# Six u buffers, K through ScalarE and VectorE, recurrence products on VectorE, token loads on GpSimd, first loads and units reordered

### Which function is being tuned?

```python
# x: (8, 4096, 1024); D = 1024, H = 1536
xn = layernorm(x)
# first branch: gated linear recurrence
gate = xn @ Wg.T                        # H wide: stage G
u = xn @ Wi.T                           # H wide: stage U
y = causal_conv4(u, conv_w) + conv_b    # per channel, 4 taps along time
ig = sigmoid(y @ lru_Wi.T + lru_bi)     # stage CI
rg = sigmoid(y @ lru_Wg.T + lru_bg)     # stage CG
alpha = exp(-8 * softplus(lam) * rg)
beta = sqrt(1 - alpha**2 + 1e-6)
h[t] = alpha[t] * h[t-1] + beta[t] * ig[t] * y[t]
a = (gelu(gate) * h) @ Wo.T             # stage O
# second branch: token-shifted channel mix
xr = mu_r * xn + (1 - mu_r) * shift(xn); xk = the same with mu_k
r = sigmoid(xr @ W_r.T)                 # stage R
k = square(relu(xk @ W_k.T))            # stage K
out = x + a + r * (k @ W_v.T)           # stage V
```

### What was edited?

- The u buffers become six (`NU = 6`), so U's eviction waits for the convolution of six channels before, not three.
- K: ScalarE evicts with Relu into the two scratch tiles, VectorE computes 0.5 r*r from there; before, VectorE evicted and ScalarE squared.
- The two products around the scan are on VectorE in all chunks; GpSimd has no arithmetic left.
- Tokens of the next chunk are loaded by GpSimd, not by ScalarE's queue. Each token tile's inverse deviation is computed by itself, ahead of the group's first chain, and its normalisation stands before `ig` instead of after the scans.
- At the start, the token tiles are alone on SyncE's queue; five first weights wait for token tiles; the identity and the vectors go through ScalarE's queue; the clearing of xn covers one column of each tile; the first halves of U's units 0 and 1 run between the transposes.
- At the end, the last O unit is added and stored in two halves.

```diff
-RING = 9
+RING, NU = 9, 6
...
-    u3 = sb("u3", [128, 3 * (T + 4)], BF16)
+    u6 = sb("u6", [128, NU * (T + 4)], BF16)
...
     def sync_program(e):
-        for t in range(2):
-            e.dma_start(xt_tile(0, t), xt_d.ap()[t * 128:(t + 1) * 128, :]).then_inc(s_xt[t], 16)
-        e.dma_start(cv_sb[:], cvec_d.ap()[:, :]).then_inc(s_cv, 16)
-        e.dma_start(iden_f[:], iden_d.ap()[:, :]).then_inc(s_id, 16)
-        for t in range(2, NT):
+        for t in range(NT):
             e.dma_start(xt_tile(0, t), xt_d.ap()[t * 128:(t + 1) * 128, :]).then_inc(s_xt[t], 16)
...
     def gpsimd_program(e):
+        def load_pair(c, k):
+
+            if k:
+                wait_normal(e, c, 2 * k - 1)
+            elif c > 1:
+                wait_normal(e, c - 1, NT - 1)
+            for t in (2 * k, 2 * k + 1):
+                e.dma_start(xt_tile(c, t),
+                            xt_d.ap()[c * T + t * 128:c * T + (t + 1) * 128, :]).then_inc(s_xg[t], 16)
+
+        behind = {0: 1, 2: 4, 3: 5, 4: 7}
+        pairs_at = {("G", 0): 0, ("CI", 7): 1, ("CI", 11): 2, ("K", 3): 3}
         for n, (stage, c, j) in enumerate(blocks):
             if is_first(n):
                 nm = W_OF[stage]
                 K = W_GEOM[nm][1]
+                if n in behind:
+                    e.wait_ge(s_xt[behind[n]], 16)
                 wait_slot_free(e, n)
                 e.dma_start(w_view(n, K), w_in[nm].ap()[j * 128:(j + 1) * 128, :]).then_inc(s_wc[n % RING], 16)
-
-        def xb(g):
-            e.wait_ge(s_ig, g + 1)
-            e.tensor_mul(tile(be3, g % 3), tile(be3, g % 3), tile(y_bf, g % NH)).then_inc(s_xbp, 1)
-
-        def gh(g):
-            e.wait_ge(s_scan, g + 1)
-            e.wait_ge(s_hc, g + 1)
-            e.tensor_mul(tile(gg_bf, g % NH), tile(gg_bf, g % NH), tile(be3, g % 3)).then_inc(s_ghp, 1)
-
-        for c in range(1, NC):
+            if c == 0 and (stage, j) in pairs_at:
+                load_pair(1, pairs_at[(stage, j)])
+        for c in range(2, NC):
             for k in range(4):
-                g = NH * c + 3 * k
-                xb(g)
-                xb(g + 1)
-                gh(g)
-                xb(g + 2)
-                gh(g + 1)
-                gh(g + 2)
+                load_pair(c, k)
 
 
...
         def normalise(c, t):
-            g = NT * c + t
-            e.wait_ge(s_rs, 2 * (g // 2) + 2)
+            e.wait_ge(s_rs, 2 * (NT * c + t + 1))
             if c:
                 e.wait_ge(s_mm, done("X", c - 1, t // 2))
             e.tensor_scalar(xnt[:, t * D:(t + 1) * D], xt_tile(c, t), mv[:, 2 * t:2 * t + 1],
...
-            if g < NH:
-                e.wait_ge(s_ig, g + 1)
-                e.tensor_mul(be, be, tile(y_bf, g % NH)).then_inc(s_xbv, 1)
+            e.wait_ge(s_ig, g + 1)
+            e.tensor_mul(be, be, tile(y_bf, g % NH)).then_inc(s_xb, 1)
 
         def scan(g):
             j = g % NH
             be = tile(be3, g % 3)
             e.wait_ge(s_al, g + 1)
-            wait_xb(e, g)
+            e.wait_ge(s_xb, g + 1)
             if g >= NH:
                 e.wait_ge(s_hc, g + 1 - NH)
             e.tensor_tensor_scan(be, tile(al3, g % 3), be, hc[:, j:j + 1], ALU.mult, ALU.add).then_inc(s_scan, 1)
             e.wait_ge(s_scan, g + 1)
             e.tensor_copy(hc[:, j:j + 1], be[:, T - 1:T]).then_inc(s_hc, 1)
-            if g < NH:
-                e.wait_ge(s_gg, g + 1)
-                e.tensor_mul(tile(gg_bf, j), tile(gg_bf, j), be).then_inc(s_ghv, 1)
-
-        def k_relu(c, j):
-            g = ND * c + j
-            e.wait_ge(s_mm, done("K", c, j))
-            if j < 2:
-                e.wait_ge(s_xk, ND * (c + 1))
-            else:
-                e.wait_ge(s_ka, g - 1)
-            e.tensor_scalar_max(tile(scr2, j % 2), psum[at[("K", c, j)] % 4][:, :], 0.0).then_inc(s_kr, 1)
+            e.wait_ge(s_gg, g + 1)
+            e.tensor_mul(tile(gg_bf, j), tile(gg_bf, j), be).then_inc(s_gh, 1)
+
+        def k_act(c, j):
+            r = tile(scr2, j % 2)
+            e.wait_ge(s_kr, ND * c + j + 1)
+            e.wait_ge(s_hx, c + 1)
+            e.scalar_tensor_tensor(xnd(j), r, 0.5, r, ALU.mult, ALU.mult).then_inc(s_ka, 1)
...
-        e.memset(xn[:], 0.0).then_inc(s_init, 1)
-        stats(0, 0)
-        stats(0, 1)
-        e.wait_ge(s_id, 16)
-        e.tensor_copy(iden[:], iden_f[:]).then_inc(s_ib, 1)
-        for k in range(4):
-            if k < 3:
-                stats(0, 2 * k + 2)
-                stats(0, 2 * k + 3)
-            normalise(0, 2 * k)
-            normalise(0, 2 * k + 1)
+        e.memset(xn[:, :].rearrange("p (j q) -> p j q", q=XP)[:, :, 1:2], 0.0).then_inc(s_init, 1)
+        for t in range(0, NT, 2):
+            stats(0, t)
+            stats(0, t + 1)
+            if t == 0:
+                e.wait_ge(s_id, 16)
+                e.tensor_copy(iden[:], iden_f[:]).then_inc(s_ib, 1)
+            normalise(0, t)
+            normalise(0, t + 1)
...
+                    normalise(c + 1, 2 * k)
+                    normalise(c + 1, 2 * k + 1)
                 ig(g)
                 if k == 3:
-                    k_relu(c, 1)
+                    k_act(c, 0)
                 ig(g + 1)
+                if k == 3:
+                    k_act(c, 1)
                 scan(g)
                 if k == 3:
-                    k_relu(c, 2)
+                    k_act(c, 2)
                 ig(g + 2)
                 scan(g + 1)
                 if k == 3:
-                    k_relu(c, 3)
+                    k_act(c, 3)
                 scan(g + 2)
-                if c + 1 < NC and k < 3:
-                    normalise(c + 1, 2 * k)
-                    normalise(c + 1, 2 * k + 1)
             for j in range(4, ND):
-                k_relu(c, j)
-            if c + 1 < NC:
-                normalise(c + 1, 6)
-                normalise(c + 1, 7)
+                k_act(c, j)
...
+                po = psum[at[("O", c, j)] % 4]
+                if c == NC - 1 and j == ND - 1:
+                    e.tensor_add(tile(res, j)[:, 0:HF], tile(res, j)[:, 0:HF], po[:, 0:HF]).then_inc(s_o, 1)
+                    e.wait_ge(s_mm, done("O", c, j) + 1)
+                    e.tensor_add(tile(res, j)[:, HF:T], tile(res, j)[:, HF:T], po[:, HF:T]).then_inc(s_o, 1)
+                else:
+                    e.tensor_add(tile(res, j), tile(res, j), po[:, :]).then_inc(s_o, 1)
...
-        def rstd_pair(c, k):
-            v = mv[:, :].rearrange("p (t two) -> p t two", two=2)[:, 2 * k:2 * k + 2, 1:2]
-            g = 4 * c + k
-            e.wait_ge(s_bn, 6 * (g + 1))
+        def inv_std(c, t):
+            v = mv[:, 2 * t + 1:2 * t + 2]
+            g = NT * c + t
+            e.wait_ge(s_bn, 3 * (g + 1))
             e.wait_ge(s_init, 2)
             if c:
-                e.wait_ge(s_rs, 2 * (g - 3))
-            e.activation(lnv[:, 2 * k:2 * k + 2], v, AF.Ln, bias=cb[:, 1:2]).then_inc(s_rs, 1)
+                e.wait_ge(s_rs, 2 * (g + 1 - NT))
+            e.activation(lnv[:, t:t + 1], v, AF.Ln, bias=cb[:, 1:2]).then_inc(s_rs, 1)
             e.wait_ge(s_rs, 2 * g + 1)
             if c:
-                e.wait_ge(s_nt, NT * (c - 1) + 2 * k + 2)
-            e.activation(rstd[:, 2 * k:2 * k + 2], lnv[:, 2 * k:2 * k + 2], AF.Exp, scale=-0.5).then_inc(s_rs, 1)
+                wait_normal(e, c - 1, t)
+            e.activation(rstd[:, t:t + 1], lnv[:, t:t + 1], AF.Exp, scale=-0.5).then_inc(s_rs, 1)
...
-        def load_xt(c, t):
-            if c > 1:
-                e.wait_ge(s_nt, NT * c + t - 1)
-            elif t >= 2:
-                e.wait_ge(s_nt, NT * c + t - 1)
-            e.dma_start(xt_tile(c, t), xt_d.ap()[c * T + t * 128:c * T + (t + 1) * 128, :]).then_inc(s_xt[t], 16)
...
-        def k_square(c, j):
-            e.wait_ge(s_kr, ND * c + j + 1)
-            e.wait_ge(s_hx, c + 1)
-            e.activation(xnd(j), tile(scr2, j % 2), AF.Square, scale=0.7071067811865476).then_inc(s_ka, 1)
...
+        e.dma_start(iden_f[:], iden_d.ap()[:, :]).then_inc(s_id, 16)
+        e.dma_start(cv_sb[:], cvec_d.ap()[:, :]).then_inc(s_cv, 16)
...
+        def k_relu(c, j):
+            g = ND * c + j
+            p = ps("K", c, j)
+            if j < 2:
+                e.wait_ge(s_xk, ND * (c + 1))
+            else:
+                e.wait_ge(s_ka, g - 1)
+            e.activation(tile(scr2, j % 2), p, AF.Relu).then_inc(s_kr, 1)
+
         for c in range(NC):
             for j in range(NH):
                 g = NH * c + j
                 p = ps("U", c, j)
-                if g >= 3:
-                    e.wait_ge(s_ho, g - 2)
-                e.activation(ud(g % 3, 3, T + 3), p, AF.Copy).then_inc(s_u, 1)
+                if g >= NU:
+                    e.wait_ge(s_ho, g + 1 - NU)
+                e.activation(ud(g % NU, 3, T + 3), p, AF.Copy).then_inc(s_u, 1)
...
                 e.activation(tile(gg_bf, j), ps("G", c, j), AF.Gelu).then_inc(s_gg, 1)
-                if c + 1 < NC and j == 1:
-                    load_xt(c + 1, 0)
```

(148 more changed lines are left out.)

### What does the profiler show before the change?

The page is one execution under the profiler, slowest core; times in us unless marked ns, Lnnn a source line. Parts: engine busy times, 40 slices in busy tenths (PEclk is TensorE's granted clock), DMA queues, the critical chain, the costliest instruction groups (busy, mean ns, idle before and its releaser), DMA issues.

```text
span 1464.2 us, 18616 instructions; the slowest of 8 cores (1459.4 to 1464.2 us)
## 1 busy us (share of the span) xinstructions
PE 1366.7 (93%) x6400; PEld 618.2 (42%) x6400; DVE 843.3 (58%) x819; ACT 561.5 (38%) x535; POOL 255.0 (17%) x156
## 2 busy tenths in 40 slices
PE   1999989899999989899999998988999999999998
PEld 1444434344444433334544443433454444444343
DVE  6798466725289555572438945556244893456252
ACT  1332566631023266662102336666111133776300
POOL 1111100110000044440000004444000000565100
PEclk9999999999999999999999999999999999999999
DMA  9589775689423232225342422223434232212442
GB/s 235 120 168 211 153 167 121 151 188 245 158 80 120 82 105 83 71 79 164 125 146 73 129 76 94 83 72 122 147 113 137 72 105 76 76 55 65 122 158 101
DMA packets 71804, 177.50 MB, mean 121 GB/s; under 512 B 8096, under 2 KB 8224, under 8 KB 71712
## 3 DMA queue, kind: packets, MB, share of 16 engines
q1 hardware_dynamic: 52128, 121.78, 26.7%
q0 software_dynamic: 11520, 25.17, 12.1%
q10 hardware_dynamic: 8064, 29.36, 5.4%
HBM read 159.51 MB, written 41.94 MB: 138 GB/s over the span
## 4 chain that ended last, share of the span: by engine, by line
PE 51%; DVE 18%; ACT 12%; issue 10%; DMA 4%; POOL 3%; ACTq 1%; DVEq 1%; SPq 0%; POOLq 0%
PE pb L593 50%; DVE scr L297 6%; DVE be L347 5%; ACT al L491 2%; ACT be L497 2%; POOL be L239 2%; ACT be L495 2%; DVE scr L293 2%; DMA res<-xt 2%; DVE xnt L277 1%; ACT trg L482 1%; DMA res<-x 1%; DVE be L335 1%; ACT be L499 1%; PE pb L615 1%
## 5 line engine op out<-in xcount | busy, mean ns | idle before, releaser
L593 PE MATMUL pb<-y_bf,ring 128*128 128x512 bf16 x2304 | 505.6, 382 | 23.2 <-ACT ti L478 23.2
L593 PE MATMUL pb<-xn,ring 128*128 128x512 bf16 x2048 | 445.3, 378 | 11.2 <-ACT u L528 11.2
L593 PEld LDWEIGHTS pb<-y_bf,ring 128*128 128x128 bf16 x2304 | 226.2, 98 | 301.9 <-issue 35.9
L593 PEld LDWEIGHTS pb<-xn,ring 128*128 128x128 bf16 x2048 | 197.5, 97 | 257.5 <-issue 16.1
L593 PE MATMUL pb<-res,ring 128*128 128x512 bf16 x1024 | 233.9, 392 | 26.7 <-DVE scr L361 16.3
L239 POOL TENSOR_TENSOR be<-be,y_bf 128x1024 f32<-128x1024 f32 x36 | 123.3, 3424 | 773.9 <-DVE be L335 773.9
L335 DVE SCALAR_TENSOR_TENSOR be<-ti,be 128x1024 f32<-128x1024 f16 x48 | 67.4, 1404 | 208.4 <-ACT be L499 208.4
L593 PEld LDWEIGHTS pb<-res,ring 128*128 128x128 bf16 x1024 | 102.1, 100 | 158.4 <-issue 46.5
L593 PE MATMUL pb<-gg_bf,ring 128*128 128x512 bf16 x768 | 166.4, 379 | 0.0
L347 DVE TENSOR_TENSOR_SCAN be<-al,hc,be 128x1024 f32<-128x1024 f32 x48 | 150.2, 3129 | 18.3 <-POOL be L239 18.3
L528 ACT ACTIVATE u<-pb 128x1024 bf16<-128x1024 f32 x48 | 49.3, 1027 | 278.7 <-PE pb L593 157.9
(11 more groups left out here) (58 smaller groups left out, 744.8 us busy)
## 6 DMA issues: line engine op xcount, KB each, us to landing
res<-x SPq DMA_DIRECT2D x32, 512.0 KB, 8.6
out<-res ACTq DMA_DIRECT2D x32, 512.0 KB, 2.7
ring<-lwi_s SPq DMA_DIRECT2D x36, 384.0 KB, 3.0
ring<-lwg_s SPq DMA_DIRECT2D x36, 384.0 KB, 3.1
xt<-xt ACTq DMA_DIRECT2D x24, 512.0 KB, 4.6
ring<-wi_s SPq DMA_DIRECT2D x36, 256.0 KB, 2.7
ring<-wg_s SPq DMA_DIRECT2D x36, 256.0 KB, 2.7
ring<-wo_s SPq DMA_DIRECT2D x24, 384.0 KB, 3.8
```

Source lines behind the costliest of these rows:

```text
L593: mm = e.matmul(psum[i % 4][:, h * HF:(h + 1) * HF], w[:, kh * 128:(kh + 1) * 128], rhs[kh][:, h * HF:(h + 1) * HF], start=(kh == 0), stop ...
```

### How fast was the old version?

| what | value |
|---|---|
| time, median of 3 runs | 1466.08 us (1464.34 to 1540.96) |
| the profiled execution: its time, its span | 1465.82 us, 1464.2 us |
| TensorE busy | 1366.7 us, 93% of the span |
| VectorE, ScalarE, GpSimd busy | 843.3, 561.5, 255.0 us |
| granted TensorE clock, by core | 0.986 to 0.991 |
| HBM read, written | 159.51, 41.94 MB |

### What did the forecast say?

The prediction took TensorE to bound the kernel, with about 97 us of idle time to win. Its terms, 32 + 11 + 8 + 1 = 52 us, gave 1414 us, range 1402 to 1434.

### Faster or slower?

New time over old: 0.9483, so faster.

The changed kernel took 1390.46 us, median of four runs (1389.67 to 1391.34), beside 1466.03 us of the kernel before on the same chip. The ratio is 0.9483, with a 95% interval of 0.9471 to 0.9496: 5.2% faster, some 76 us.

What follows compares the result with a forecast made beforehand.

Steps and rivals of the forecast that it cites:

- the place, TensorE's idle time: TensorE, busy 1366.7 of 1464.2 us: what can be won is its idle time, about 97 us.
- The sum of 52 us: Whole kernel: savings of 32 (gates), 11 (u buffers), 8 (start) and 1 us (split end), giving 1414 us.
- the 33.6 us of waits for the gates: TensorE's waits for ScalarE's ti, 33.6 us, laid to queue order, not work; 32 us expected back.
- The remedy named: Token loads moved from ScalarE's queue to GpSimd, so gates no longer stand behind them: nearly all back, 32 us.
- about 4.5 us of waiting for K in each chunk, as before: K through ScalarE, then VectorE, by two scratch tiles: about 4.5 us waiting a chunk; the 16.3 us stay.
- The danger that was named: K's relay stalls TensorE: 8 tiles a chunk, each held by scan and product, cost 115 us, giving 1529 us.
- the scans should all take 2.36 us: VectorE's scans, 3.13 us on average beside GpSimd, should all take 2.36, as in the first chunk.
- the products are off the path: Products on VectorE add 36 x 2 x 1.23 us; a gate triple needs some 24 us against TensorE's six 5.2 us units.
- the start should give 8 us: Start: held-back weights, no 6.9 us memset and two early half units should give 8 us.
- six u buffers give 11 us: TensorE's waits for the u copies: six u buffers give back the 11.2 us, summed as 11.
- the split end 1: End of the kernel: splitting it gives 1 us.

### Why the forecast gave too little

The forecast was 1414 us, the time 1390.46. Faster was right, and so was the place, TensorE's idle time. The sum of 52 us was too small: 74.9 us of span came back.

**The main cause.** The kernel before tied ScalarE's gates to VectorE's last operation of each group of three channels: the next chunk's token loads stood in ScalarE's queue ahead of the gates, they waited for a normalisation, VectorE did that normalisation after its scans, and GpSimd's multiplications lengthened scans and normalisation. With these three parts of the change taken back together the kernel took 1445.3 us, so they hold 3.6% of the time before, 52 us of the 76. They work as a chain, not as a sum: taking back the place of the loads alone cost 0 (1390.2 us), that of the normalisation alone 9 (1399.9), both 28 (1418.5), the products alone 7 (1397.8).

**Forecast: the token loads in ScalarE's queue cost the 33.6 us of waits for the gates, and with the loads on GpSimd nearly all comes back.** The size of the wait was right: it fell by 30.8 us, to 2.8, and 32 was forecast. The remedy named was one of two. With the loads put back in ScalarE's queue the waits for the gates were 2.7 us, because the normalisation now comes ahead of the recurrence and had ended 13 us before the queue came to the load. The loads on GpSimd alone would have done most of the work: with the loads on GpSimd and the normalisation late again the waits were 10.8 us, with both taken back 25.5. These runs have the products on VectorE; neither move was run alone with GpSimd multiplying.

**The step that failed first: a wait was priced at its own length.** TensorE's busy time fell by 16.0 us for the same matmuls, and the forecast had no term for it. Before, a wait of 4.6 us was followed by over 4 us at a granted clock of 0.50; K and R units ran at 0.95 to 0.97 over the stage, after the change at 1.00. Of the clock's two levels, 1.2 and 2.4 GHz, TensorE had fallen to the lower one behind many of its waits. Held against the same matmuls at full pace, some 11 us of busy time were lost behind waits for the gates and some 6 behind waits for K, as an estimate; the new start lost some 3 us more than the old one. The three parts together brought the loss back: a wait of 4.51 us, then 0.50 and 0.76 in the next two stretches of 2 us, and 0.987 over the span, where the changed kernel has 0.997. With loads and normalisation alone taken back there were 25.5 us of waits for the gates, none above 2.0 us, and the clock over the span was 0.996. The Trainium skill, "TensorE: Matmul & The Clock Gate", section "What's actually happening", says that the throttled state is the default and that activity releases it; this trace agrees, with 0.50 after 4.6 us of idle time. The length of a wait did not settle it alone: behind 3.35 us in the kernel before the clock was 1.00, and behind one wait of 1.98 us it fell to 0.50. Why those differ is open.

**Forecast: about 4.5 us of waiting for K in each chunk, as before.** This was the second failure: the term was set at nothing saved. The waits fell from 16.3 to 5.9 us, about 1.8 us in each of the first three chunks and 0.6 in the last. With K evicted by VectorE again they were 20.3 us, the clock of the K and R units was 0.95, and the kernel took 1413.6 us: by the ratios some 20 us. ScalarE's Relu frees the PSUM tile without standing behind VectorE's scans; only the scratch tile still depends on them. The quiet GpSimd has a part in it too: with the products alone on GpSimd the K waits rose from 5.9 to 9.8 us. Short scans alone do not do it: in the first chunk before, where GpSimd multiplied nothing and the scans took 2.35 us, the K waits were 4.1 us. The danger that was named, a relay that holds each tile for a scan and a product, 115 us in all, did not come; the longest wait was 1.2 us.

**Forecast: the scans should all take 2.36 us, and the products are off the path.** Right: 2.345 us over 48 scans, and TensorE waits 2.8 us for the gates. A product takes 1.23 us on VectorE; on GpSimd the first of the two took 3.42 on average, between 2.13 undisturbed and 4.1 beside a VectorE operation, the second 2.48. The Trainium skill, "GPSIMD Engine Reference", section "Engine selection", gives elementwise work on two inputs to VectorE and calls GpSimd about twice as slow, and its section "Specifications" says that the two share their SBUF interfaces, with contention when VectorE reads two SBUF inputs; the trace agrees, with a factor of 1.7 undisturbed and 2.8 on average and with scans of 4.07 us beside a multiplication.

**Forecast: the start should give 8 us.** It gave about 2: CI began 3.84 us sooner, 1.70 of it a u wait. Idle time fell by 5.0 us, but busy time up to CI rose by 2.9. The early half units ran at 394 ns a matmul. That is near the pace at which U goes on from 38.65 us, where the granted clock is 0.59, but the row of the half units itself reads 1.00, so the clock is not shown to be the cause there. The transposes behind them held the eviction after which the last tile's inverse deviation stood in ScalarE's order. This is read from the timeline; no run took the half units out.

**Forecast: six u buffers give 11 us, the split end 1.** Both as forecast by the trace: the wait for u went from 11.2 us to nothing, and the time from TensorE's last matmul to the end from 4.4 to 3.2 us. Neither was run alone.

Put together, from the trace: 30.8 us for the gates, 11.2 for u, 10.4 for K, 5.0 of idle time at the start and 1.2 at the end make 58.6 us of idle time, and 16.0 us of busy time come on top. The clock and K are what the sum of 52 lacked. The shares of the runs are not to be added to each other: the 52 us of the three parts hold some K waits and clock too, as do the 20 us of K's eviction.

### What carries over to other kernels?

When a busy engine waits for something in another engine's queue, follow that queue one step further, to what its own head waits for: here moving one end, the normalisation, undid the tie, and moving the other, the loads, about two thirds of it. Before pricing a wait on TensorE, look at the granted clock in the stretch behind it: waits of about 4.5 us here cost themselves and the slow matmuls that followed, most of the short ones only themselves, and the length alone does not tell. And parts that share one chain are not to be added up: 0, 9 and 7 us alone were 52 together.

### What did the runs show of the hardware?

A GpSimd multiplication and a VectorE operation that shares no data with it delay each other, and here the one that began second was the one that took longer. With all three parts taken back, a scan that began first kept its 2.35 us, and the multiplication beside it took 4.04 instead of 2.13:

```profile
586.88 2.35 DVE L352 TENSOR_TENSOR_SCAN be<-al,hc,be 128x1024 f32<-128x1024 f32 x1
587.10 4.04 POOL L242 TENSOR_TENSOR be<-be,y_bf 128x1024 f32<-128x1024 f32 x1 [3.96 <-DVE be L340]
```

The next two scans began behind a multiplication and took 4.22 and 4.07 us, and of two normalisations the one that began behind a multiplication took 2.62 us, an undisturbed one 0.8. GpSimd's spans in a profile are rough, so the order is read from starts that lie 0.1 to 1.1 us apart.

The clock did not follow the sum of idle time: 25.5 us of waits of up to 2.0 us left it at 1.00 behind all but one of them, while waits of about 4.5 us were followed by stretches at 0.50. Nor did it follow the length of the single wait: in the kernel before it was 1.00 behind waits of 3.27 and 3.35 us and 0.68 behind one of 2.07 us.
